# Second layer of a two-layer graph kernel: six of eight block aggregations in pairs by seven products

**Profile.** One profiled execution on the slowest core, in us unless ns is written; L12 is line 12 of the kernel. 1 busy time (PEld: TensorE's weight loads), 2 busy tenths in 40 slices (PEclk: granted clock), 3 DMA queues, 4 the chain that ended last, 5 costly groups with the idle time before them and its releaser, 6 DMA issues.

```text
span 870.6 us, 15066 instructions
## 1 busy us (share of the span) xinstructions
PE 833.4 (96%) x5830; PEld 577.7 (66%) x5830; DVE 617.4 (71%) x1721; ACT 339.0 (39%) x427; POOL 30.3 (3%) x44
## 2 busy tenths in 40 slices
PE   6889899999999999999999879899999999999996
PEld 5776666767767777777777667786455555555585
DVE  3789867877797797798777687798454554454465
ACT  4899756766765665555444332122000000000000
POOL 1110000000000000000000000000000000000000
PEclk9999999999999999999999999999999999999999
DMA  8854999989989999999999999790211011011000
GB/s 306 260 187 139 261 335 332 254 232 262 271 243 270 284 266 251 274 238 248 249 224 251 228 206 198 152 152 8 49 49 25 28 40 31 27 35 37 25 26 25
DMA packets 243719, 151.87 MB, mean 174 GB/s; under 512 B 159808, under 2 KB 235456, under 8 KB 235456
## 3 DMA queue, kind: packets, MB, share of 16 engines
q1 hardware_dynamic: 243376, 150.65, 68.0%
q10 hardware_dynamic: 272, 0.26, 0.1%
HBM read 76.94 MB, written 35.91 MB: 130 GB/s over the span
## 4 chain that ended last, share of the span: by engine, by line
issue 89%; DVE 4%; PE 3%; ACT 2%; POOL 1%; DMA 1%; POOLq 0%; DVEq 0%; ACTq 0%
PE ps L511 2%; PE ps L500 1%; DVE values L1044 1%; DVE mask L967 1%; ACT square_junk L766 1%; ACT similar L775 1%; DVE mask L962 1%; DMA Ph<-in_L_gnn_W_dram 1%; PE ps L525 0%; ACT edges L785 0%; DVE exps_split L1074 0%; DVE Ph L1102 0%; POOL rstd L473 0%; DVE Pl L1102 0%; DVE mask L996 0%
## 5 line engine op out<-in xcount | busy, mean ns | idle before, releaser
L626 PE MATMUL ps<-values,Ph 128*128 128x257 f16 x1024 | 279.1, 273 | 12.5 <-DVE Pl L1102 7.4
L628 PE MATMUL ps<-values,Ph 128*128 128x256 f16 x1024 | 280.0, 273 | 0.0
L630 PE MATMUL ps<-values,Pl 128*128 128x257 f16 x1024 | 278.3, 272 | 0.0
L673 PE MATMUL ps<-mask,values 128*128 128x512 f16 x896 | 195.7, 379 | 0.4 <-DVE mask L996 0.4
L583 PE MATMUL ps<-similar 128*128 128x512 f16 (+2 forms) x864 | 188.0, 366 | 2.5 <-DVE exps_split L1074 2.5
L996 DVE TENSOR_SCALAR mask<-words 128x512 uint16<-128x512 uint16 (+1 forms) x544 | 127.8, 279 | 54.3 <-PE ps L673 46.3
L673 PEld LDWEIGHTS ps<-mask,values 128*128 128x128 f16 x896 | 87.6, 98 | 103.6 <-DVE mask L996 0.9
L823 ACT ACTIVATE ps<-ps,exp_bias 128x1024 f32<-128x1024 f32 (+5 forms) x80 | 76.2, 953 | 155.6 <-PE ps L583 155.6
L583 PEld LDWEIGHTS ps<-similar 128*128 128x128 f16 x864 | 82.9, 98 | 80.0 <-DVE exps_split L1074 3.0
L785 ACT ACTIVATE edges<-adj_in,minus_half 128x2048 uint8<-128x2048 int32 x64 | 128.6, 2010 | 11.1 <-DMA adj_in<-in_adj_dram 10.9
L1074 DVE TENSOR_TENSOR exps_split<-ps,exps_split 128x1024 f16<-128x1024 f32 (+5 forms) x80 | 84.3, 1054 | 58.3 <-ACT exps_split L834 58.1
(11 more groups left out here) (113 smaller groups left out, 569.8 us busy)
## 6 DMA issues: line engine op xcount, KB each, us to landing
adj_in<-in_adj_dram SPq DMA_DIRECT2D x64, 1024.0 KB, 6.1
kept_exps<-exps_split SPq DMA_DIRECT2D x112, 256.0 KB, 3.7
X<-in_x_dram SPq DMA_DIRECT2D x4, 1024.0 KB, 8.4
out_dram<-similar SPq DMA_DIRECT2D x7, 512.0 KB, 2.9
mirror_in<-kept_exps SPq DMA_TRANSPOSE x130, 4.2
exps_split<-in_x_dram SPq DMA_DIRECT2D x4, 512.0 KB, 4.7
mirror_in<-in_x_dram SPq DMA_DIRECT2D x4, 512.0 KB, 4.9
kept_exps<-exps_split SPq DMA_DIRECT2D x6, 192.0 KB, 2.7
```

What stands on the lines that cost most here:

```text
L626: nc.tensor.matmul(out_ps[:, t, 0:D + 1], hi, row[:, 0:D + 1], start=first and kk == 0, stop=False, skip_group_check=True)
L628: nc.tensor.matmul(out_ps[:, t, 0:D], hi, row[:, LOW:LOW + D], start=False, stop=False, skip_group_check=True)
L630: last = nc.tensor.matmul(out_ps[:, t, 0:D + 1], lo, row[:, 0:D + 1], start=False, stop=end and kk == 1, skip_group_check=True)
L673: last = nc.tensor.matmul(ps[:, k, :], x1s[:, ds(jb, 1), at:at + P].rearrange("p o n -> p (o n)"), mask16[:, b, :], start=first and b == 0 ...
```

**Old kernel.**

- median of 3 runs: 875.11 us (874.8 to 878.43)
- profiled execution, its own time: 872.44 us, span 870.6 us
- PE busy: 833.4 us, 96% of the span
- DVE busy: 617.4 us, 71%
- ACT busy: 339.0 us, 39%
- POOL busy: 30.3 us, 3%
- second layer: from about 600 us to the end

**Reference program.**

```python
def _L1_gnn_ref(x, adj, W_self, b_self, W_nb, b_nb, W_comb, b_comb):
    mask = (adj > 0).astype(x.dtype)
    deg = jnp.sum(mask, axis=1, keepdims=True)
    agg = mask @ x / jnp.maximum(deg, 1.0)
    self_f = x @ W_self + b_self
    nb_f = agg @ W_nb + b_nb
    out = jnp.concatenate([self_f, nb_f], axis=-1) @ W_comb + b_comb
    return jax.nn.relu(out)
...
x = _layernorm(x + _L0_gnn_ref(x, adj, L0_gnn_W), axis=-1)   # masked cosine attention
x = _layernorm(x + _L1_gnn_ref(x, adj, ...), axis=-1)
```

**Modification.** Seven products for a pair of blocks.

Block 3 is aggregated first as before, and block 7 last, in halves. The others go in the pairs (0, 4), (1, 5), (2, 6). For a pair, the mask (two blocks of rows against two halves of the neighbours) and x (two halves of the neighbours against two halves of the columns) are 2 x 2 matrices of blocks, multiplied by seven products P1 to P7 in place of eight. A "duo" is two of the 16 neighbour tiles of each half: 7 products of 4 matmuls, 8 duos a pair. VectorE makes the edge operands of a duo (`prepare`: two unpackings of 128x2048 and four sums or differences of 128x1024), in three slots. The four differences of x (`differences`) are made on VectorE, for two of four parts in the first layer, for two in the second, and split into high and low on ScalarE and VectorE. The seven sums stand in PSUM banks 0 to 6; ScalarE takes out four, GpSimd adds them with each other, VectorE adds the other three. Features now go tile by tile through bank 7, one tile behind a duo; for blocks 5 and 6 (the pair behind the others) they go between the halves of block 7. The norm's last step moves from VectorE to ScalarE, but for block 7. X1_SCALE is 512.

The diff, cut to its core:

```diff
...
-X1_SCALE = 2048.0
+X1_SCALE = 512.0
+PAIRS = NS // 2 - 1
+DUOS = 8
+SLOTS = 3
+TERMS = ("P1", "P5", "P7", "P6", "P2", "P4", "P3")
+BLOCK_ORDER = (3, 0, 4, 1, 5, 2, 6, 7)
...
+                       Pl[:, :, :, :].rearrange("p q k w -> p (q k w)"))]
+        edge = [a.rearrange("p (j i c w) -> p j i c w", j=2, i=2, c=2) for a, _ in slot_pairs]
+        edge16 = [a.bitcast(f16).rearrange("p (j i c w) -> p j i c w", j=2, i=2, c=2) for a, _ in slot_pairs]
+        S = [a.rearrange("p (m c w) -> p m c w", m=4, c=2) for _, a in slot_pairs]
+        half_mask = slot_pairs[1][0].rearrange("p (b w) -> p b w", w=SW)
+        half_mask16 = half_mask.bitcast(f16)
...
             nc.gpsimd.tensor_tensor(out=mscale[:, 1:2], in0=mscale[:, 1:2], in1=minus_half[:, 0:1],
...
+            def power(at):
...
+            def add_parts(p):
+                pool.wait_ge(parts_kept, 4 * p + 4)
+                nc.gpsimd.tensor_tensor(out=part6, in0=part1, in1=part6, op=ALU.add).then_inc(parts_added, 1)
+                pool.wait_ge(parts_added, 4 * p + 1)
+                nc.gpsimd.tensor_tensor(out=part7, in0=part6, in1=part7, op=ALU.add).then_inc(parts_added, 1)
+                pool.wait_ge(parts_added, 4 * p + 2)
+                nc.gpsimd.tensor_tensor(out=part6, in0=part6, in1=part5, op=ALU.add).then_inc(parts_added, 1)
+                pool.wait_ge(parts_added, 4 * p + 3)
+                nc.gpsimd.tensor_tensor(out=part5, in0=part7, in1=part5, op=ALU.add).then_inc(parts_added, 1)
+            for p in range(PAIRS):
+                add_parts(p)
+                if p > 0:
+                    power(NS + 2 * p)
+                power(NS + 2 * p + 1)
+            for q in range(2 * PAIRS, NS + 1):
+                power(NS + q)
...
@@ -660,36 +725,81 @@
...
-            def aggregate(s, c, bs=range(BITS), ready=None, start=None):
...
+            def aggregate(c, bs=range(BITS)):
                 for b in bs:
-                    pe.wait_ge(mask_ready, BITS * (NC * s + c) + b + 1 if ready is None else ready)
...
                     for k in range(KD):
                         for h in range(2):
-                            jb = NC * b + c
                             at = (LOW if h else 0) + k * P
-                            last = nc.tensor.matmul(ps[:, k, :],
...
-                                                    mask16[:, b, :],
-                                                    start=first and b == 0 and h == 0,
-                                                    stop=end and b == BITS - 1 and h == 1, skip_group_check=True)
+                            last = nc.tensor.matmul(ps[:, 2 + k, :], x1s[:, NC * b + c, at:at + P], mask16[:, b, :],
+                                                    start=c == 0 and b == 0 and h == 0,
+                                                    stop=c == NC - 1 and b == BITS - 1 and h == 1, skip_group_check=True)
                     last.then_inc(mask_used, 1)
...
-                aggregate(0, 2)
+                aggregate(0, [BITS - 1])
+                aggregate(1, [BITS - 1])
+                aggregate(2)
                 pe.wait_ge(x1_split, 5)
+                aggregate(NC - 1)
...
+            def term(name, g, c):
+                b, ch = g % DUOS // 2, g % 2
+                t = 2 * ch + c
+                m, s = edge16[slot_of(g)], S[slot_of(g)]
+                upper, lower = x1s[:, SUB * b + t, :], x1s[:, SUB * b + t + NT // 2, :]
+                if name == "P1":
+                    return m[:, 0, 0, c, :], (upper[:, 0:P], upper[:, LOW:LOW + P])
+                if name == "P2":
+                    return m[:, 1, 0, c, :], (lower[:, 0:P], lower[:, LOW:LOW + P])
+                if name == "P3":
+                    return s[:, 3, c, :], (lower[:, P:D], lower[:, LOW + P:LOW + D])
+                if name == "P4":
+                    return m[:, 1, 1, c, :], (T[b][:, 3, 0, t, :], T[b][:, 3, 1, t, :])
+                if name == "P5":
+                    return s[:, 0, c, :], (T[b][:, 0, 0, t, :], T[b][:, 0, 1, t, :])
+                if name == "P6":
+                    return s[:, 2, c, :], (T[b][:, 2, 0, t, :], T[b][:, 2, 1, t, :])
+                return s[:, 1, c, :], (T[b][:, 1, 0, t, :], T[b][:, 1, 1, t, :])
+            def multiply(g, names=TERMS):
+                p, j = g // DUOS, g % DUOS
+                if p == 0:
+                    pe.wait_ge(t_split, j // 2 + 1)
+                pe.wait_ge(duo_edges, g + 1)
+                for name in names:
+                    bank = TERMS.index(name)
+                    if name in ("P5", "P7", "P6", "P3"):
+                        pe.wait_ge(duo_sums, 4 * g + 1 + ("P5", "P7", "P6", "P3").index(name))
+                    if g == 0 and bank in (2, 3):
+                        pe.wait_ge(agg_copied, 1)
+                    if p > 0 and j == 0:
+                        if bank < 4:
+                            pe.wait_ge(parts_kept, 4 * (p - 1) + bank + 1)
+                        else:
+                            pe.wait_ge(agg_ready, 4 * (p - 1) + {"P2": 1, "P3": 2, "P4": 3}[name])
+                    for c in range(2):
+                        moving, halves = term(name, g, c)
+                        for h in range(2):
+                            last = nc.tensor.matmul(ps[:, bank, :], halves[h], moving,
+                                                    start=j == 0 and c == 0 and h == 0,
+                                                    stop=j == DUOS - 1 and c == 1 and h == 1, skip_group_check=True)
+                    if name == names[-1]:
+                        last.then_inc(duo_used, 1)
+                    elif j == DUOS - 1:
+                        last.then_inc(term_done, 1)
...
-            def own_features(s):
-                pe.wait_ge(x1t_in[s % 2], 16 * 2 * SUB * (s // 2 + 1))
...
+                pe.wait_ge(x1t_in[q % 2], 16 * 2 * SUB * (q // 2 + 1))
                 pe.wait_ge(m_split, 1)
-                since(pe, feat_sum, SUB * s)
-                for t in range(SUB):
-                    last = times_m(ps[:, 4 + t, 0:D], x1T[s % 2], t, 0)
-                last.then_inc(own_done, 1)
...
-            def neighbour_features(s, t0=0, t1=SUB):
...
+            def neighbour_tile(q, t, bank):
+                times_m(ps[:, bank, D:2 * D], aggT[q % 2], t, 1).then_inc(feat_done, 1)
+            def features(n, bank=7):
+                since(pe, feat_sum, n if n < SUB * (NS - 3) else n - 1)
+                own_tile(n // SUB, n % SUB, bank)
+                pe.wait_ge(agg_copied, n // SUB + 1)
+                neighbour_tile(n // SUB, n % SUB, bank)
...
+                    features(g - 1)
+                if g >= DUOS:
+                    features(g - DUOS + SUB)
+            last_q = NS - 1
+            n = SUB * (NS - 2)
+            pe.wait_ge(parts_kept, 4 * PAIRS - 2)
             aggregate_half(0, 0)
-            neighbour_features(NS - 2)
-            for c in range(1, NC - 1):
+            aggregate_half(0, 1)
+            pe.wait_ge(agg_ready, 4 * PAIRS)
+            for c in (2, 3):
+                features(n - 4 + 2 * (c - 2), 6)
+                features(n - 3 + 2 * (c - 2), 7)
                 aggregate_half(0, c)
-            own_features(NS - 1)
-            aggregate_half(0, NC - 1)
+            features(n, 6)
+            features(n + 1, 7)
+            for t in range(SUB // 2):
+                own_tile(last_q, t, 4 + t).then_inc(own_first, 1)
             aggregate_half(1, 0)
-            neighbour_features(NS - 1, 0, SUB // 2)
-            for c in range(1, NC):
-                aggregate_half(1, c)
-            neighbour_features(NS - 1, SUB // 2, SUB)
+            features(n + 2, 6)
+            features(n + 3, 7)
+            aggregate_half(1, 1)
+            pe.wait_ge(feat_sum, n + 4)
+            for t in range(SUB // 2, SUB):
+                own_tile(last_q, t, 4 + t)
+            aggregate_half(1, 2, range(BITS // 2))
+            pe.wait_ge(agg_copied, NS)
+            pe.wait_ge(feat_b, n + 4 + 2)
+            for t in range(SUB // 2):
+                neighbour_tile(last_q, t, 4 + t)
+            aggregate_half(1, 2, range(BITS // 2, BITS))
+            aggregate_half(1, 3)
+            pe.wait_ge(agg_copied, NS + 1)
+            pe.wait_ge(feat_b, n + 4 + SUB)
+            for t in range(SUB // 2, SUB):
...
@@ -867,6 +999,14 @@
                 nc.scalar.mul(x1c[:, ds(c, 1), 0:b1, 0:D].rearrange("p o b d -> p (o b) d"),
                               Xc[:, ds(c, 1), 0:b1, :].rearrange("p o b d -> p (o b) d"), X1_SCALE).then_inc(x1_hi, 1)
+            def high_differences(b):
+                act.wait_ge(t_made, b + 1)
+                since(act, t_split, b)
+                for i, t in t_parts[b]:
+                    last = nc.scalar.mul(T[b][:, i:i + t.shape[1], 0, :, :], t, X1_SCALE)
...
                         iteration(s, c)
+                    if s in (NS - 3, NS - 2) and c == 2:
+                        high_differences(s - (NS - 3))
```

(247 more changed lines are left out.)

164 lines of the change are left out of this document (91 added, 73 removed).

**Outcome.** The kernel needs nearly the same time, 0.42% more.

The changed kernel takes 879.48 us (median of 11 runs, 874.12 to 881.1); the kernel before took 875.11 us beside it (871.18 to 878.48). The ratio is 1.0042, 95% interval [1.0022, 1.0062]: slower by 0.4%. The profiled execution took 880.12 us, its span is 877.8 us, against 870.6 us before.

The account below looks back on a forecast made before the run. The prediction took TensorE as the bound in the second layer. From 875.1 us it took 20.8 us for removed matmuls and added 12 us of TensorE losses, giving 866 us, range 857 to 877.

Parts of the forecast that it names:

- 12 us for all that stands against the gain: Whole kernel: TensorE's expected losses in the first pair, at pair boundaries, in block 7 and the first layer, added as 12 us.
- The removed matmuls, 20.8 us: Second layer, TensorE: each pair takes 224 matmuls instead of 256; three pairs save 96 at 0.216 us, all on the path.
- The matmuls of the features: Second layer, TensorE: they stay, at 0.10 us each, 12 of them beside 28 aggregation matmuls in a duo's 7.3 us.
- VectorE's price for a duo: Second layer, VectorE: operands 4.2 us, feature tile about 1.5, moments 0.7; 6.4 us a duo beside TensorE's 7.3.
- GpSimd's additions: Taking the sums out: some 9 us a pair on VectorE, half waiting for GpSimd, nearest row 1.0 us for four elements.
- VectorE needs about 60 us of the 59 that TensorE needs for a pair: Second-layer pairs: duo work plus some 9 us for taking sums out fills VectorE; the three slots don't absorb all.
- The waits by place: Second layer: TensorE loses 3 us in the first pair, 3 at pair boundaries, 5 among the halves of block 7.
- The first layer: First layer: TensorE loses 1 to 2 us for 10 us of VectorE work put in.
- The rival named for the other side: Duo sums at 1.22 us: VectorE paces two pairs, 37 us more, about 893 us; slower by over 0.5% got 0.11.

**Why the prediction was wrong.**

The forecast was 866 us, 9 us faster, with a range from 857 to 877 us; measured were 879.48 us, beside 875.11 before.

**The main cause.** The seven products take 96 matmuls of 0.216 us from TensorE, 20.8 us, and this gain is real. It was lost because the order of VectorE's instructions, and one buffer shared by the transposed rows of two blocks, make TensorE wait for 18.7 us in the second layer (1.7 before), and because TensorE's clock was at its lower level in five places behind these waits, for another 8.0 us. With VectorE's same instructions in another order and an own place for the rows of block 7, the waits fell to 3.4 us, the lower clock was gone from the layer ahead of its last matmul, and the kernel took 857.06 us, 0.9804 [0.9759, 0.985] of the kernel before. The order alone brought 864.74 us, the own place alone 873.87.

**The step that failed: 12 us for all that stands against the gain.** The forecast took each wait at its own length. It put the lower clock behind a wait at nothing, where it cost 8.0 us, and it had no term for the wait for the transposed rows of block 7, 4.7 us. These two are 12.7 of the 16.0 us by which the profiled spans (+7.2 us) miss the sum (-8.8 us). The waits that VectorE caused in the second layer were forecast at 11 us and came to 12.3 more than before. That these are close is luck: neither the places nor the reason were right, as the next paragraphs show.

**The removed matmuls, 20.8 us: right.** The work was TensorE's alone and on the path. With most of the waits removed, the second layer took 254.1 us instead of 272.8. The matmuls of the features, priced at 0.10 us, took 0.109, but there are as many of them in both kernels.

**VectorE's price for a duo (two neighbour tiles of each half), 4.2 us for its operands and 6.4 with a feature tile and its share of the moments: near.** The two unpackings took 1.29 us, the four sums 0.69 us each with overlap, 4.0 us in all; a feature tile took 1.4 us, where 1.5 were forecast. GpSimd's additions, for which there was only a row of four elements at 1.0 us, took 1.27 us for 512. The Trainium skill (GPSIMD Engine Reference, section 3.1) gives about 2.6 cycles an element at 1.2 GHz for an operation with two inputs, by which 512 elements would be an estimated 1.1 us; this trace is near it.

**"VectorE needs about 60 us of the 59 that TensorE needs for a pair": this reason for the waits failed too.** The forecast placed its waits by the order of the work, but took as their reason that VectorE has more work than time, and that the three slots can't absorb it. But VectorE wasn't full. From ScalarE's first read of the first pair's sums to its first read of the second pair's, in the changed kernel (length; busy time and count of PE, PEld, DVE, ACT, POOL; clock; DMA):

```profile
683.83:745.36 61.53, 59.49 (x310) 30.70 (x309) 47.34 (x88) 6.84 (x12) 6.11 (x5) 0.97 0.09 26
```

VectorE was busy for 47.3 of 61.5 us. And with the same work in another order (208.5 us busy in the layer against 208.1) the waits for feature tiles, 10.0 us, went to nothing. What binds is which piece comes first when VectorE is behind. Features go through one PSUM bank, so TensorE's next tile needs VectorE to have read the last one; but VectorE first made the operands of a duo that TensorE would want one and a half duos later. The timeline of the changed kernel at the boundary between the second and the third pair (start, length, what):

```profile
755.21 1.28 DVE L1547 TENSOR_TENSOR edges<-mixed,edges 128x512 f16<-128x512 f32 x2
...
756.42 0.68 DVE L1547 TENSOR_TENSOR edges<-M,edges 128x512 f16<-128x512 f32 x1
...
757.02 1.28 DVE L1177 TENSOR_SCALAR mirror_in<-words 128x2048 uint16<-128x2048 uint16 x2
...
760.39 0.69 DVE L1454 TENSOR_TENSOR mirror_in<-mirror_in 128x1024 f16<-128x1024 f16 x1
...
761.01 0.48 DVE L1557 SCALAR_TENSOR_TENSOR sums<-ps,mscale,bias 128x256 f32<-128x256 f32 x1
...
761.52 0.48 DVE L1566 SCALAR_TENSOR_TENSOR sums<-ps,rdeg,sums 128x256 f32<-128x256 f32 x1
...
762.06 1.05 PE L808 MATMUL ps<-adj_in 128*128 128x256 f16 x6 [4.26 <-DVE sums L1566]
```

The operands take the 4 us from 757.0 to 761.0; the tile that TensorE waits for is read behind them, and TensorE's wait is 4.26 us. The tile's matmuls had ended at 751.8 us, in a time in which VectorE stood idle for 2.0 us for GpSimd.

**The waits by place.** Forecast in the first pair were 3 us: measured 2.0, and 2.1 ahead of it, most of it where differences stood in front of the masks of block 3. At the pair boundaries 3 us were forecast: 2.0 and 4.3. Between the halves of block 7, 5 us were forecast for crowded feature tiles: those cost 1.7, but 4.7 came from the transposes. The eight transposes of block 7 may start only when the own features of block 2, the sixth in order, are done, because both use one buffer; they are issued from 833.7 us on, for 10.2 us, and TensorE was ready for them at 840.4. Ahead of the last feature matmuls stands a wait of 1.9 us, where the kernel before has one of 1.3.

**The first layer: the size right by luck.** 1 to 2 us were forecast for 10 us of VectorE work put in there; up to 600 us VectorE was busy for 7.3 us more than before, and the layer ended 1.7 us later. But TensorE's waits in it were no longer than before (27.5 us against 28.0). What the trace shows in their place is 17 matmuls at half pace from 509.9 to 513.4 us, behind a wait of 2.5 us, worth 1.7 us. Whether the work put in brought the lower clock about isn't shown.

**The lower clock, 8.0 us: missing from the sum.** The forecast priced a wait at its own length. Here, in the second layer, the waits of 2.0, 2.0, 4.3 and 4.7 us, and two of 0.4 and 1.7 us close together, were followed by matmuls at half pace, worth 1.2 to 1.7 us each time. Where a changed order or an own buffer took such a wait away, the clock stayed full. Where 44 useless matmuls filled the wait of 4.7 us but for 0.9, the 12 behind it went at 0.11 us instead of 0.21, at a granted clock of 1.00 instead of 0.57. The Trainium skill (TensorE: Matmul & The Clock Gate, "What's actually happening") says that the array's clock is at 1.2 GHz by default and after it was idle; by that rule a wait can cost more than its length, and these five places agree. Not every wait did it: behind the one of 1.7 us at 831 us, that of 1.1 us in the reordered kernel, and one of 2.9 us in the first layer of the kernel before the clock stayed full. What tells the two kinds apart isn't shown.

**The rival named for the other side** was that the sums of a duo go at the pace that the same width takes with float32 inputs, 1.22 us, for some 893 us. They went at 0.69 us. The kernel did get slower, but by another way.

**What stays open.** About 1.3 of the 7.2 us between the two profiled spans are in no term. What each of the moves in VectorE's order brings alone was not tried, and of the five places with the lower clock only one was filled with matmuls.

**What to carry to other kernels.**

When two engines' totals for a stage are nearly equal, a sum of busy times doesn't say whether one waits: write down, for every buffer with one place, when it is filled and who must read it before it is filled again, and let the engine that is behind do first what the other needs first. Include the DMA queue in that: a block that is moved in the order of the work moves the release of its buffers too. Don't price a wait of TensorE at its length alone: behind a wait its matmuls went at half pace in six places here, for 1.2 to 1.7 us each, though behind others, one of 2.9 us among them, they didn't.

**What the hardware showed that was not expected.**

GpSimd and VectorE slowed each other where their additions met. In the changed kernel VectorE either waited while GpSimd added, or took one of its inputs from PSUM, and neither was slowed: an addition of 128x512 took 1.27 us, and VectorE's float32 operation of that size beside it 0.69. With VectorE's instructions in another order and an own place for the rows of block 7, a sum of VectorE on two operands in SBUF falls between two additions (the timeline of that kernel):

```profile
737.68 1.74 POOL L538 TENSOR_TENSOR mixed<-M,mixed 128x512 f32<-128x512 f32 x1 [20.91 <-ACT mixed L1080]
738.31 1.66 DVE L1470 TENSOR_TENSOR exps_split<-mask,exps_split 128x1024 f16<-128x1024 f16 x1
...
739.50 1.60 POOL L540 TENSOR_TENSOR mixed<-mixed 128x512 f32<-128x512 f32 x1
```

VectorE's sum took 1.66 us instead of 0.69, and GpSimd's two additions 1.74 and 1.60 instead of 1.27. The Trainium skill (SBUF — State Buffer, "SBUF: two separate sides") describes a pair of ports that the two engines share. Where a VectorE operation has two inputs in SBUF and one of GpSimd reads SBUF, whichever starts first has the pair for its whole instruction, and the other waits. These lines agree with it: VectorE's sum ends about 0.6 us after GpSimd's first addition, and GpSimd's second about 1.1 us after that sum.
